# Candidate sets of two tiles in place of three, and a rare body as a loop, in a four-layer graph network kernel

## The chip, the cores and the metric

One Trainium2 chip; the same program runs on 8 cores, one graph signal (batch element) on each. The metric is the device time of the slowest core, in microseconds (us). Engines: PE is TensorE (PEld its weight loads), DVE VectorE, ACT ScalarE, POOL GpSimd, SP the engine that issues transfers.

## The reference, cut to what matters

```python
h = jnp.maximum(_layernorm(x), 0.0); x = x + _L0_gnn_ref(h, H, adj, ...)   # hypergraph layer
h = jnp.maximum(_layernorm(x), 0.0); x = x + _L1_gnn_ref(h, adj, ...)      # three steps of message passing
h = jnp.maximum(_layernorm(x), 0.0); x = x + _L2_gnn_ref(h, adj, ...)      # attention, 8 heads, then one
h = jnp.maximum(_layernorm(x), 0.0); x = x + _L3_gnn_ref(h, adj, W)        # normalised propagation

# layer 0: every node n weighs its hyperedges e
all_he = jax.nn.elu(beta[..., None] * h[:, None, :, :] + (1.0 - beta[..., None]) * agg[:, :, None, :])
logits2 = jnp.where(H[None, :, :] > 0, se[:, None, :], NEG)
coefs1 = jax.nn.softmax(logits2, axis=-1)
g = jnp.einsum('bne,benf->bnf', coefs1, all_he)

# layer 2, one head
def gat_layer(x, graph, W, b):
    h = x @ W
    s = jnp.einsum('bnd,bmd->bnm', h, h) * graph
    s = jnp.where(s == 0.0, NEG_INF, s)
    a = jax.nn.softmax(s, axis=2)
    return jnp.einsum('bnm,bmd->bnd', a, h) + b
```

x is 8 x 1024 x 64, adj 1024 x 1024 with 0 and 1 and a full diagonal, denser for nodes of low number; H is 1024 x 64, with few entries in a row.

## The kernel before

The 1024 nodes lie in 8 tiles of 128 partitions. The host orders the nodes so that 64 groups of 16 nodes carry about the same number of edges. All instructions are written out by hand for each engine, in the order in which it runs them, with semaphores between the engines; there is no scheduler.

**First layer.** Each node has up to `SLOTS` = 10 hyperedges in slots. `gathered(t)` (L589, 30 matmuls) fetches the edge features of tile t by a selection matrix, DVE and POOL blend them, ACT takes the exponential, `summed(tt)` (L648) adds the slots. If a node has more than 10 edges, a rare body runs once for each further slot: `more_tensor`, `more_scalar` and `more_vector` (from L367 on), called by `if_more` (L359 to L361), which compares a loaded flag and branches on each of PE, ACT and DVE. In the kernel before the body stands in the program 54 times, one for each k from 11 to 64. On PE the branch lies behind three filler matmuls (`unread`, L183) and ahead of `gathered(5)`, the reciprocal degrees (L633) and two adjacency products (L282); on DVE between the reciprocal at L999 and a memset (L1005) whose flag `summed(0)` waits for.

**Third layer, the gather.** For each group of 16 nodes only those other nodes matter that have an edge into the group. DVE marks them (`anyb`), PE numbers them by prefix sums (`pos`, L1116 and L1119) within each *set* of tiles, and `choose` (L1222) writes a 0/1 selection `Sel` with one column for each rank k up to the set's capacity `CAPS`. Sets and capacities before:

```python
SETS = ((0, 3), (3, 6), (6, 8))
CAPS = (47, 47, 34)
```

128 columns hold the candidates of a group. `distances(blk)` (L1264) applies `Sel` to the mask, blocks 0 to 3 before the head matrices (L1285), 4 to 7 after them. `gathered(u)` (L1318) then fetches the candidates' features, as three bf16 parts p1, p2, p3 of each value: for each of four octets (8 blocks of group pairs) and each set, 2 x 3 matmuls a tile, the two of a pair writing to the two halves of the partitions of one PSUM bank. Their moving operand has 8 x cap columns: 376 or 272. Bank u % 6 is used again by set u + 6, which waits until set u is copied to `Xc` (which lies over `adjT`): the copies alternate between ACT (L1452) and DVE (L1533). After each octet from the second on, PE transposes the candidates of the octet before (`neighbours_turned`, L1330), and ACT (L1456) and DVE (L1537) copy one bank each. DVE starts its copies only after `other_entries` (L276), eight passes over `adjT` that look for entries other than 0 and 1; `checked()` compares the number of candidates with the capacities. If any bound is broken, a general path of full attention runs on all engines after the result is written (L1993 on), and writes it again. `scores(0)` (L1346) comes after the last octet.

Of the kernel before, what the change touches and what calls it, by code (L numbers as in the profile page):

```python
# [13 lines left out]
E = 64  # L14
P = 128
# [13 lines left out]
BLOCKS = GROUPS // 2  # L29
SETS = ((0, 3), (3, 6), (6, 8))  # L30
CAPS = (47, 47, 34)
SET_AT = (0, 47, 94)
COLS = sum(CAPS)
# [52 lines left out]
def gnn_stack(nc, x, adj_t, adj_n, w0, w1, out):  # L86
# [18 lines left out]
    with life:  # L105
# [173 lines left out]
        def adjacency_product(dst, src, q):  # L279

            for par in range(2):
# [24 lines left out]
        mrow = sb("mrow", [1, 2, E], scope=l0)  # L306
        more = sb("more", [1, 1], scope=l0)
        hW, hWi = sb("hW", [P, T, F + 1], scope=l0), sb("hWi", [P, T, F], scope=l0)
        alT = sb("alT", [P, TT, P], scope=l0)
# [27 lines left out]
                        "b2 ind ind_out ind_pre ind_tanh gT pre tanh_g dif dif_tanh mixed back added stats")  # L337
        m_ = sems("more", "own chosen gathered small exp_small z exp_z done")
        ln0 = sems("ln0", LN)
# [23 lines left out]
        def more_flag(eng):  # L363
            eng.wait_ge(k_["flags"], 1)
            return eng.value_load(flags[0:1, 0:1])

        def more_tensor(eng):  # L367
            for i in range(E - SLOTS):
                eng.wait_ge(m_["chosen"], i + 1)
                for tt in range(TT):  # L370
                    for par in range(2):
                        for j in range(3):
                            mm = nc.tensor.matmul(got_more(par)[:, tt, :], selx[half(par), columns_of(tt)],
                                                  G[half(par), j, :], start=j == 0, stop=j == 2)
                mm.then_inc(m_["gathered"], 1)

        def more_scalar(eng):
            for i in range(E - SLOTS):
                eng.wait_ge(m_["small"], 2 * i + 2)
                nc.scalar.activation(xs2[:, :, :], xs2[:, :, :], ACT.Exp).then_inc(m_["exp_small"], 1)  # L380
                eng.wait_ge(m_["z"], 2 * i + 2)
                nc.scalar.activation(xe[:, :, :], xz[:, :, :], ACT.Exp, bias=neg_one[:, :]).then_inc(m_["exp_z"], 1)

        def more_vector(eng):
            st = Steps(eng, m_["own"])

            def per_f(col):
                return col[:, :].unsqueeze(2).to_broadcast([P, T, F])
            for i in range(E - SLOTS):
                k = SLOTS + i  # L390
                nc.vector.tensor_scalar(selx[:, :], rank[:, :], float(k + 1), None, ALU.is_equal)\
                    .then_inc(m_["chosen"], 1)
                eng.wait_ge(m_["gathered"], i + 1)
                for par in range(2):
# [8 lines left out]
                                                   got[:, :, 0:F], ALU.subtract))  # L403
                st.did(nc.vector.tensor_scalar(xvalid[:, :], cnt[:, :], float(k + 1), None, ALU.is_ge))
                st.wait()
                eng.wait_ge(m_["exp_small"], i + 1)
                st.did(nc.vector.tensor_scalar(xbeta[:, :], xs2[:, 0, :], 1.0, None, ALU.add))
# [10 lines left out]
                eng.wait_ge(m_["z"], 2 * i + 2)  # L418
                eng.wait_ge(m_["exp_z"], i + 1)
                st.did(nc.vector.scalar_tensor_tensor(xe[:, :, :], xe[:, :, :], 1.0, xz[:, :, :], ALU.min, ALU.max))  # L420
# [3 lines left out]
                st.did(nc.vector.tensor_tensor(extra[:, :, :], extra[:, :, :], xe[:, :, :], ALU.add))  # L424
                st.wait()

        with nc.Block() as block:
# [617 lines left out]
        picks = sb("picks", [P, T * N * 4], bf16, scope=l2)  # L1045
        Sel = picks[:, 0:T * 2 * OCTS * CAPS[0] * 8].rearrange("p (g c b) -> p g c b", c=CAPS[0], b=8)
        rep = sb("rep", [P, T, HEADS, ROWS], bf16, scope=l2)
# [25 lines left out]
        with ExitStack():  # L1073
# [105 lines left out]
            def _(eng):  # L1179
# [38 lines left out]

                def choose(ks, tiles):
                    of = pos[:, 0:tiles * GROUPS].rearrange("p (o b) -> p o b", b=8)  # L1220
                    for k in ks:
                        nc.vector.tensor_scalar(Sel[:, 0:tiles * 2 * OCTS, k, :], of, float(k + 1), None, ALU.is_equal)\  # L1222
# [28 lines left out]
        with ExitStack():  # L1251
            @block.tensor
            def _(eng):

                def distances(blk):
                    par, o = divmod(blk, OCTS)
                    for q in range(T):
                        s, cap = q // 3, CAPS[q // 3]
                        at = blk % 2 * 2 * COLS + 2 * SET_AT[s]
                        for j in range(4):  # L1260
                            b0 = 8 * o + 2 * j
                            g0 = (q * 2 + par) * OCTS + o
# [8 lines left out]
                eng.wait_ge(v_["chosen"], CAPS[0])  # L1271
                distances(0)
# [27 lines left out]
                def gathered(u):  # L1300
                    o, s = divmod(u, 3)
                    if u < 2:
# [19 lines left out]
                def neighbours_turned(v):  # L1322
                    if v % 2 == 0:
                        last = 3 * (v // 2) + 2
                        eng.wait_ge(q_["xc_s"], last // 2 + 1)
                        eng.wait_ge(q_["xc_v"], (last + 1) // 2)
# [82 lines left out]
            def gathered_to(u):  # L1409
                o, s = divmod(u, 3)  # L1410
                return Xc[:, 8 * o:8 * o + 8, SET_AT[s]:SET_AT[s] + CAPS[s]].rearrange("p b c -> p c b"), \
# [13 lines left out]
            def _(eng):  # L1425
# [62 lines left out]
            def _(eng):  # L1488
# [28 lines left out]
                def checked():  # L1517
                    eng.wait_ge(v_["g_sq"], 1)
                    st.did(nc.vector.tensor_reduce(bad[:, 0:1], pos[:, 0:SETS[2][0] * GROUPS], X, ALU.max))
                    st.did(nc.vector.tensor_reduce(bad[:, 4:5], pos[:, SETS[2][0] * GROUPS:], X, ALU.max))  # L1520
# [3 lines left out]
                    st.did(nc.vector.tensor_scalar(bad[:, 0:1], bad[:, 0:1], float(CAPS[0]), None, ALU.is_gt))  # L1524
                    st.did(nc.vector.tensor_scalar(bad[:, 4:5], bad[:, 4:5], float(CAPS[2]), None, ALU.is_gt))
# [716 lines left out]
```

## Time and profile before

| | |
|---|---|
| median of 3 runs | 253.29 us (253.16 to 253.46) |
| the profiled execution | 253.33 us |
| its span, slowest core (7) | 251.6 us |
| spans of the cores | 246.9 to 251.6 us |
| PE busy | 226.8 us (90%), 2469 matmuls |
| DVE busy | 168.5 us (67%) |
| ACT busy | 115.3 us (46%) |
| POOL busy | 33.9 us (13%) |

The span runs from the first to the last instruction of a core; the time of the execution holds what lies around it too. Busy shares are averages over stages with different limits, so a change in one stage is read from that stage: which wait ends last there. "issue" stands for idle time in which an engine waited for nothing that the profile shows. The granted clock is that of PE, as a share of 2.4 GHz.

### The profile page before, as it was taken

To read this page: it belongs to the slowest core of one execution; us is meant where nothing else is said; L and a number is where in the kernel's file an instruction comes from. 1 tells how busy PE (TensorE), PEld (TensorE's weight loads), DVE (VectorE), ACT (ScalarE), POOL (GpSimd) and SP (SyncE) were. 2 spreads that over 40 slices of the span, in tenths; PEclk is the share of its full clock that TensorE was granted. 3 is DMA by queue.
4 is the path that set the end of the run, shared out by engine and by line. 5 is a ranking of instruction groups with operands and counts; after the bars stand their busy time and mean duration, and the time that the engine had idled before them with its cause. 6 is when DMAs were issued, how large, how long until landed. Compare 5 with 4: busy or idle time off the path is not lost.

```text
span 251.6 us, 6725 instructions; the slowest of 8 cores (246.9 to 251.6 us)
## 1 busy us (share of the span) xinstructions
PE 226.8 (90%) x2469; PEld 156.6 (62%) x2469; DVE 168.5 (67%) x439; ACT 115.3 (46%) x307; POOL 33.9 (13%) x64
## 2 busy tenths in 40 slices
PE   7959998699987989999999998999899987999981
PEld 7746355486876656667487786777662334678530
DVE  3675858447945799935997367788737768847632
ACT  2521251205341952415433368999737537555100
POOL 5420328428506000000000000000000000000000
PEclk9999599689999999999999999999999999999999
DMA  6999000000000791000000000000029700000001
GB/s 154 302 332 332 29 4 10 5 1 3 4 0 0 122 182 35 0 3 3 0 4 3 3 0 1 3 3 1 4 76 297 297 0 0 5 0 3 0 0 51
DMA packets 2058, 14.28 MB, mean 57 GB/s; under 512 B 224, under 2 KB 224, under 8 KB 736
## 3 DMA queue, kind: packets, MB, share of 16 engines
q1 hardware_dynamic: 1872, 11.64, 14.3%
q0 software_dynamic: 144, 2.10, 4.6%
q8 instruction: 24, 0.39, 0.7%
q14 instruction: 18, 0.15, 0.2%
HBM read 15.57 MB, written 0.26 MB: 63 GB/s over the span
## 4 chain that ended last, share of the span: by engine, by line
PE 48%; DVE 12%; issue 5%; ACT 2%; DVEq 0%; ACTq 0%
PE ps L1318 6%; PE ps L1093 6%; DVE OT L1192 4%; PE ps L1666 3%; PE ps L1718 3%; PE ps L1675 3%; PE ps L282 3%; PE ps L1285 3%; PE ps L1363 3%; PE ps L1346 3%; PE ps L1707 2%; PE ps L183 2%; DVE picks L1868 2%; ACT adjM L1466 2%; PE ps L1698 2%
## 5 line engine op out<-in xcount | busy, mean ns | idle before, releaser
L183 PE MATMUL ps<-ones 128*128 128x128 f32 x176 | 25.4, 290 | 2.3 <-POOL ones L444 1.6
L183 PEld LDWEIGHTS ps<-ones 128*128 128x128 f32 x176 | 22.9, 203 | 4.4 <-issue 4.3
L1466 ACT ACTIVATE adjM<-ps,nmax 128x128 f32<-128x128 f32 x64 | 22.5, 375 | 0.0
L1093 PE MATMUL ps<-adjT,hn 128*64 128x256 f32 x192 | 21.6, 381 | 0.0
L1093 PEld LDWEIGHTS ps<-adjT,hn 128*64 128x64 f32 x192 | 13.4, 137 | 7.2 <-issue 0.7
L1318 PE MATMUL ps<-picks,p 128*64 128x376 bf16 (+1 forms) x192 | 14.8, 312 | 0.0
L480 POOL TENSOR_TENSOR dd<-dd,beta 128x640 f32<-128x640 f32 x8 | 10.9, 1370 | 21.9 <-DVE beta L931 12.4
L1466 ACT ACTIVATION_READ_ACCUMULATOR adjM<-ps,nmax 128x1 f32 x64 | 13.9, 217 | 0.0
L1854 DVE SCALAR_TENSOR_TENSOR picks<-picks 128x512 f32<-128x512 f32 x16 | 10.0, 686 | 5.0 <-ACT picks L1796 5.0
L1318 PEld LDWEIGHTS ps<-picks,p 128*64 128x64 bf16 x192 | 10.9, 110 | 3.5 <-issue 0.3
L1363 PE MATMUL ps<-ident,adjM 128*128 128x128 f32 x64 | 10.0, 279 | 3.2 <-DVE adjM L1549 3.2
L1796 ACT ACTIVATE picks<-ps,w_s 128x512 f32<-128x512 f32 x16 | 9.9, 692 | 6.3 <-PE ps L1675 4.0
L1541 DVE TENSOR_REDUCE nmax<-ps 128x4 f32<-128x512 f32 x16 | 10.9, 686 | 2.3 <-PE ps L1352 2.3
L487 POOL TENSOR_TENSOR ee<-ee,wgt 128x640 f32<-128x640 f32 x8 | 11.1, 1396 | 9.4 <-DVE ee L925 8.8
L1549 DVE TENSOR_TENSOR adjM<-adjM,rz 128x512 f32<-128x512 f32 x16 | 11.1, 692 | 1.7
L282 PE MATMUL ps<-adjT,hWi 128*64 128x512 f32 x32 | 11.9, 835 | 0.0
L1475 ACT ACTIVATE adjM<-ps 128x512 f32<-128x512 f32 x16 | 9.6, 599 | 3.4 <-PE ps L1363 3.3
L1807 ACT ACTIVATE picks<-picks,ntop 128x1024 f32<-128x1024 f32 x8 | 9.2, 1146 | 4.2 <-DVE ntop L1872 4.0
L589 PEld LDWEIGHTS ps<-G,sel 64*128 64x128 bf16 x240 | 7.6, 95 | 5.0 <-issue 4.9
L1868 DVE CUSTOM_DVE_ANT_0 picks<-ps,adj 128x1024 f32<-128x1024 f32 x8 | 9.8, 1224 | 1.2 <-DVE tick L1866 0.5
L648 PEld LDWEIGHTS ps<-ident,ee 128*64 128x64 f32 x160 | 9.8, 143 | 0.9 <-issue 0.6
L1707 PE MATMUL ps<-ident,picks 128*128 128x128 f32 x64 | 8.6, 278 | 1.8 <-DVE picks L1877 1.3
(330 smaller groups left out, 478.3 us busy)
## 6 DMA issues: line engine op xcount, KB each, us to landing
adjT<-adj_t SPq DMA_DIRECT2D x8, 1024.0 KB, 13.5
adj<-adj_n POOLq DMA_DIRECT2D x1, 2048.0 KB, 15.4
w_s<-w SPq DMA_DIRECT2D x1, 1701.0 KB, 22.9
w_s<-w SPq DMA_DIRECT2D x1, 704.5 KB, 7.7
w_s<-w SPq DMA_DIRECT2D x1, 257.0 KB, 2.9
xs<-x SPq DMA_DIRECT2D x1, 256.0 KB, 2.6
out<-adj SPq DMA_DIRECT2D x1, 256.0 KB, 2.9
```

What stands on the lines that cost most here:

```text
L183: nc.tensor.matmul(bank[b][:, 0:P], ones[:, :], ones[:, :], start=True, stop=True)
L282: mm = nc.tensor.matmul(dst[half(par), :], src[:, q, :], adjT[:, q, par * HALF:(par + 1) * HALF], start=q == 0, stop=q == T - 1)
L480: nc.gpsimd.tensor_tensor(dd[:, t % RING, :, :], dd[:, t % RING, :, :], beta[:, t, :].unsqueeze(2).to_broadcast([P, SLOTS, F]), ALU.mult)\
L487: nc.gpsimd.tensor_tensor(ee[:, t, :, :], ee[:, t, :, :], wgt[:, t, :].unsqueeze(2).to_broadcast([P, SLOTS, F]), ALU.mult)\
L1093: mm = nc.tensor.matmul(hid_in[a][half(par), :], hn[:, q, :], adjT[:, q, at:at + HALF // 2], start=False, stop=q == T - 1, skip_group_chec ...
L1318: mm = nc.tensor.matmul(bank[u % 6][half(par), 0:8 * cap], part[:, q, :], Sel[:, g0, 0:cap, :], start=q == q0 and j == 0, stop=q == q1 - 1 ...
L1363: mm = nc.tensor.transpose(bank[4 + par][:, i * P:(i + 1) * P], Pb[:, s % 2, par, i, :], ident[:, :])
L1466: nc.scalar.activation(Pb[:, s % 2, par, i, :], bank[2 * (s % 2) + par][:, i * COLS:(i + 1) * COLS], ACT.Exp, bias=top_g[:, s, par, i:i + ...
L1541: nc.vector.tensor_reduce(top_g[:, s, par, :], bank[2 * (s % 2) + par].rearrange("p (b c) -> p b c", b=WIDE), X, ALU.max, negate=True).the ...
L1549: nc.vector.tensor_tensor(Pb[:, s % 2, par, :, :], Pb[:, s % 2, par, :, :], rz[:, s, par, :].unsqueeze(2).to_broadcast([P, WIDE, COLS]), A ...
L1707: mm = nc.tensor.transpose(bank[4 + j // 4][:, j % 4 * P:(j % 4 + 1) * P], Po[:, t % 2, j * P:(j + 1) * P], ident[:, :])
L1868: nc.vector.tensor_tensor_reduce(U[:, t % 2, :], ps[:, b:b + 2, :].rearrange("p a n -> p (a n)"), adj16[:, t, :], 1.0, -3.0e38, ALU.mult, ...
```

## The change

The sets become four of two tiles, with capacities 31, 31, 31 and 35 (again 128 columns), and everything that runs over sets follows: selections, position sums, distances, gather matmuls (248 or 280 columns), copies (ACT sets 0 and 2 of every octet, DVE 1 and 3), and their semaphore counts. `scores(0)` waits for two more copies. The body for the rare slots becomes a loop of 54 rounds (`Fori`) with a counter in a tile (`slot`) and semaphores that are cleared in each round.

```diff
-SETS = ((0, 3), (3, 6), (6, 8))
-CAPS = (47, 47, 34)
-SET_AT = (0, 47, 94)
+SETS = ((0, 2), (2, 4), (4, 6), (6, 8))
+CAPS = (31, 31, 31, 35)
+SET_AT = (0, 31, 62, 93)
+CAP, CAP_LAST, SPLIT = CAPS[0], CAPS[-1], SETS[-1][0]
...
+        def passed(eng, sem, value):
+            eng.wait_ge(sem, value)
+            eng.sem_clear(sem)
         def more_tensor(eng):
-            for i in range(E - SLOTS):
-                eng.wait_ge(m_["chosen"], i + 1)
+            with eng.Fori(0, E - SLOTS):
+                passed(eng, m_["chosen"], 1)
...
         def more_scalar(eng):
-            for i in range(E - SLOTS):
-                eng.wait_ge(m_["small"], 2 * i + 2)
+            with eng.Fori(0, E - SLOTS):
+                passed(eng, m_["small"], 2)
...
         def more_vector(eng):
-            st = Steps(eng, m_["own"])
...
-            for i in range(E - SLOTS):
-                k = SLOTS + i
-                nc.vector.tensor_scalar(selx[:, :], rank[:, :], float(k + 1), None, ALU.is_equal)\
+            nc.vector.memset(slot[:, :], float(SLOTS + 1)).then_inc(m_["slot"], 1)
+            with eng.Fori(0, E - SLOTS):
+                st = Steps(eng, m_["own"])
+                passed(eng, m_["slot"], 1)
+                nc.vector.tensor_scalar(selx[:, :], rank[:, :], slot[:, :], None, ALU.is_equal)\
...
+                eng.sem_clear(m_["own"])
+                nc.vector.tensor_scalar(slot[:, :], slot[:, :], 1.0, None, ALU.add).then_inc(m_["slot"], 1)
...
-                def choose(ks, tiles):
-                    of = pos[:, 0:tiles * GROUPS].rearrange("p (o b) -> p o b", b=8)
+                def choose(ks, q0):
+                    of = pos[:, q0 * GROUPS:].rearrange("p (o b) -> p o b", b=8)
...
-                choose(range(CAPS[2]), T)
+                choose(range(CAP), 0)
                 v_out(2)
-                choose(range(CAPS[2], CAPS[0]), SETS[1][1])
+                choose(range(CAP, CAP_LAST), SPLIT)
...
-                        s, cap = q // 3, CAPS[q // 3]
+                        s, cap = q // 2, CAPS[q // 2]
...
                 for o in range(OCTS):
-                    for s in range(3):
-                        gathered(3 * o + s)
+                    for s in range(len(SETS)):
+                        gathered(len(SETS) * o + s)
...
                     if s == 0:
                         eng.wait_ge(v_["rep"], T)
+                        eng.wait_ge(q_["xc_s"], len(SETS) // 2 * OCTS - 1)
+                        eng.wait_ge(q_["xc_v"], len(SETS) // 2 * OCTS - 1)
...
-                    for u in range(3 * o + o % 2, 3 * o + 3, 2):
+                    for u in range(len(SETS) * o, len(SETS) * (o + 1), 2):
...
-                    for u in range(3 * o + 1 - o % 2, 3 * o + 3, 2):
+                    for u in range(len(SETS) * o + 1, len(SETS) * (o + 1), 2):
```

On PE at the rare branch of the first layer, before (G and selx belong to the rare body, G and sel to `gathered(5)`):

```order
L183 MATMUL ps<-ones 128x128 x3
L360 COMPARE_AND_BRANCH
L373 MATMUL ps<-G,selx 128x66 x1296
L360 UNCONDITIONAL_BRANCH
L585 UNCONDITIONAL_BRANCH
L589 MATMUL ps<-G,sel 128x64 x30
L633 MATMUL ps<-ident,rdeg 64x128 x8
```

and now:

```order
L184 MATMUL ps<-ones 128x128 x3
L362 COMPARE_AND_BRANCH
L375 UNCONDITIONAL_BRANCH
L372 ISA
L380 MATMUL ps<-G,selx 128x66 x24
L375 REGISTER_ALU
L375 COMPARE_AND_BRANCH
L362 UNCONDITIONAL_BRANCH
L595 UNCONDITIONAL_BRANCH
L599 MATMUL ps<-G,sel 128x64 x30
L643 MATMUL ps<-ident,rdeg 64x128 x8
```

What runs ahead of the branch and behind it is unchanged; between them stand 24 matmuls in place of 1296.

On DVE at the start of the gather, before: L276 is `other_entries`, L1519 to L1526 are `checked()`, "COPY adjT<-ps 128x47x8" is the copy of a gathered set to `Xc`, 128x512 that of a transposed bank:

```order
L276 SCALAR_TENSOR_TENSOR OT,odd_n<-adjT 128x1024 x3
L1533 COPY adjT<-ps 128x47x8
L1519 TENSOR_REDUCE bad<-pos 128x1
...
L1526 TENSOR_SCALAR bad<-bad 128x1
L1533 COPY adjT<-ps 128x47x8
L1533 COPY adjT<-ps 128x34x8
L1537 COPY adjT<-ps 128x512
L1533 COPY adjT<-ps 128x47x8
```

and now:

```order
L277 SCALAR_TENSOR_TENSOR OT,odd_n<-adjT 128x1024 x3
L1545 COPY adjT<-ps 128x31x8
L1545 COPY adjT<-ps 128x35x8
L1531 TENSOR_REDUCE bad<-pos 128x1
...
L1538 TENSOR_SCALAR bad<-bad 128x1
L1545 COPY adjT<-ps 128x31x8
L1545 COPY adjT<-ps 128x35x8
L1549 COPY adjT<-ps 128x512
```

DVE copies two sets of the first octet in place of one, both ahead of `checked()`, and two of every later octet.

## Rows read from the trace of the kernel before

**Rows 1.** View of cores: span of each, mean granted clock.
```profile
core 4: 249.3 us, clock 0.981
...
core 7: 251.6 us, clock 0.970
```
**Rows 2.** Page, part 2: PE's granted clock in 40 slices, core 7, in tenths.
```profile
PEclk9999599689999999999999999999999999999999
```
**Rows 3.** Chain of waits, core 7, 124 to 146 us: start, us, what.
```profile
124.64 2.69 PE ps L1264 x128
...
128.36 7.12 PE ps L1318 x96
135.48 1.02 PE ps L1330 x8
136.50 3.68 PE ps L1318 x48
...
145.91 0.30 PE ps L1346
```
**Rows 4.** Timeline of PE, core 7: start, us, instructions, [idle before <-releaser].
```profile
41.55 0.94 PE L183 MATMUL ps<-ones 128*128 128x128 f32 x6
43.14 1.05 PE L589 MATMUL ps<-G,sel 64*128 64x64 bf16 x30 [0.66 <-issue]
...
46.41 1.75 PE L633 MATMUL ps<-ident,rdeg 128*64 128x128 f32 x14 [1.97 <-issue]
...
54.46 1.06 PE L589 MATMUL ps<-G,sel 64*128 64x64 bf16 x30
```
**Rows 5.** Timeline of DVE, core 7.
```profile
43.15 0.20 DVE L999 RECIPROCAL rdeg<-rdeg 128x8 f32<-128x8 f32 x1
46.00 0.06 DVE L1005 MEMSET more<- 1x1 f32 x1 [2.65 <-issue]
```
**Rows 6.** View of source line L360, PE's sequencer: duration ns, start us.
```profile
L360 PEldq COMPARE_BRANCH  x1: 3848/3848/3848, 39.1 to 39.1; - x1
```
**Rows 7.** Page, part 3: a queue of instruction packets.
```profile
q8 instruction: 24, 0.39, 0.7%
```
**Rows 8.** View of windows, PE, cores 4 and 7: length, busy, clock, DMA share, GB/s.
```profile
core 4: us, PE busy (x), PEclk, DMA share, GB/s
46.40:52.40 6.00, 5.45 (x78) 1.00 0.02 5
...
core 7: us, PE busy (x), PEclk, DMA share, GB/s
46.40:52.40 6.00, 6.00 (x33) 0.50 0.02 4
```
**Rows 9.** Timeline of PE, core 4.
```profile
43.68 1.05 PE L589 MATMUL ps<-G,sel 64*128 64x64 bf16 x30 [0.56 <-issue]
...
46.95 0.98 PE L633 MATMUL ps<-ident,rdeg 128*64 128x128 f32 x14 [1.97 <-issue]
...
49.43 2.40 PE L648 MATMUL ps<-ident,ee 128*64 128x128 f32 x39
...
52.09 1.06 PE L589 MATMUL ps<-G,sel 64*128 64x64 bf16 x30
```
**Rows 10.** Groups by form, core 7, 111 to 152 us: DVE's copies: busy us, mean ns.
```profile
L1533 DVE COPY adjT<-ps 128x376 f32<-128x376 f32 x4 | 3.3, 813 | 3.3 <-PE ps L1318 3.2 <-DVE OT L276 0.2
...
L1533 DVE COPY adjT<-ps 128x272 f32<-128x272 f32 x2 | 1.3, 630 | 1.4 <-PE ps L1318 1.3
```
**Rows 11.** Timeline of DVE, core 7, start of the gather.
```profile
131.52 1.22 DVE L276 SCALAR_TENSOR_TENSOR OT<-adjT 128x1024 bf16<-128x1024 f32 x1
...
132.92 0.82 DVE L1533 COPY adjT<-ps 128x376 f32<-128x376 f32 x1 [0.17 <-DVE OT L276]
...
134.72 1.49 DVE L1533 COPY adjT<-ps 128x376 f32<-128x376 f32 x2
```
**Rows 12.** Timeline of PE, core 7, start of the second layer.
```profile
77.68 0.46 PE L1078 MATMUL ps<-w_s 128*128 128x128 f32 x2 [1.43 <-PEq L103]
```

More of the change, by code:

```diff
@@ L307, in gnn_stack @@
         more = sb("more", [1, 1], scope=l0)
+        slot = sb("slot", [P, 1], scope=l0)
         hW, hWi = sb("hW", [P, T, F + 1], scope=l0), sb("hWi", [P, T, F], scope=l0)
@@ L337, in gnn_stack @@
                         "b2 ind ind_out ind_pre ind_tanh gT pre tanh_g dif dif_tanh mixed back added stats")
-        m_ = sems("more", "own chosen gathered small exp_small z exp_z done")
+        m_ = sems("more", "own slot chosen gathered small exp_small z exp_z done")
         ln0 = sems("ln0", LN)
@@ L377, in more_scalar @@
         def more_scalar(eng):
-            for i in range(E - SLOTS):
-                eng.wait_ge(m_["small"], 2 * i + 2)
+            with eng.Fori(0, E - SLOTS):
+                passed(eng, m_["small"], 2)
                 nc.scalar.activation(xs2[:, :, :], xs2[:, :, :], ACT.Exp).then_inc(m_["exp_small"], 1)
-                eng.wait_ge(m_["z"], 2 * i + 2)
+                passed(eng, m_["z"], 2)
                 nc.scalar.activation(xe[:, :, :], xz[:, :, :], ACT.Exp, bias=neg_one[:, :]).then_inc(m_["exp_z"], 1)
         def more_vector(eng):
-            st = Steps(eng, m_["own"])
             def per_f(col):
                 return col[:, :].unsqueeze(2).to_broadcast([P, T, F])
-            for i in range(E - SLOTS):
-                k = SLOTS + i
-                nc.vector.tensor_scalar(selx[:, :], rank[:, :], float(k + 1), None, ALU.is_equal)\
+            nc.vector.memset(slot[:, :], float(SLOTS + 1)).then_inc(m_["slot"], 1)
[3 more added lines that the diff above has]
+                nc.vector.tensor_scalar(selx[:, :], rank[:, :], slot[:, :], None, ALU.is_equal)\
                     .then_inc(m_["chosen"], 1)
-                eng.wait_ge(m_["gathered"], i + 1)
+                st.did(nc.vector.tensor_scalar(xvalid[:, :], cnt[:, :], slot[:, :], None, ALU.is_ge))
+                passed(eng, m_["gathered"], 1)
                 for par in range(2):
@@ L403, in more_vector @@
                                                    got[:, :, 0:F], ALU.subtract))
-                st.did(nc.vector.tensor_scalar(xvalid[:, :], cnt[:, :], float(k + 1), None, ALU.is_ge))
                 st.wait()
-                eng.wait_ge(m_["exp_small"], i + 1)
+                passed(eng, m_["exp_small"], 1)
                 st.did(nc.vector.tensor_scalar(xbeta[:, :], xs2[:, 0, :], 1.0, None, ALU.add))
@@ L417, in more_vector @@
                                                    got_more(par)[:, :, 0:F], ALU.add, ALU.add).then_inc(m_["z"], 1)
-                eng.wait_ge(m_["z"], 2 * i + 2)
-                eng.wait_ge(m_["exp_z"], i + 1)
+                passed(eng, m_["exp_z"], 1)
                 st.did(nc.vector.scalar_tensor_tensor(xe[:, :, :], xe[:, :, :], 1.0, xz[:, :, :], ALU.min, ALU.max))
@@ L425, in more_vector @@
                 st.wait()
+                eng.sem_clear(m_["own"])
+                nc.vector.tensor_scalar(slot[:, :], slot[:, :], 1.0, None, ALU.add).then_inc(m_["slot"], 1)
+            passed(eng, m_["slot"], 1)
         with nc.Block() as block:
@@ L1045, in gnn_stack @@
         picks = sb("picks", [P, T * N * 4], bf16, scope=l2)
-        Sel = picks[:, 0:T * 2 * OCTS * CAPS[0] * 8].rearrange("p (g c b) -> p g c b", c=CAPS[0], b=8)
+        Sel = picks[:, 0:T * 2 * OCTS * CAP_LAST * 8].rearrange("p (g c b) -> p g c b", c=CAP_LAST, b=8)
         rep = sb("rep", [P, T, HEADS, ROWS], bf16, scope=l2)
@@ L1217, in _ @@
                 eng.wait_ge(v_["posm"], 1)
-                def choose(ks, tiles):
-                    of = pos[:, 0:tiles * GROUPS].rearrange("p (o b) -> p o b", b=8)
+                def choose(ks, q0):
+                    of = pos[:, q0 * GROUPS:].rearrange("p (o b) -> p o b", b=8)
                     for k in ks:
-                        nc.vector.tensor_scalar(Sel[:, 0:tiles * 2 * OCTS, k, :], of, float(k + 1), None, ALU.is_equal)\
+                        nc.vector.tensor_scalar(Sel[:, q0 * 2 * OCTS:, k, :], of, float(k + 1), None, ALU.is_equal)\
                             .then_inc(v_["chosen"], 1)
-                choose(range(CAPS[2]), T)
+                choose(range(CAP), 0)
                 v_out(2)
-                choose(range(CAPS[2], CAPS[0]), SETS[1][1])
+                choose(range(CAP, CAP_LAST), SPLIT)
                 nc.vector.tensor_tensor(xs[:, :, :], xs[:, :, :], w["b2_row"].unsqueeze(1).to_broadcast([P, T, F]),
@@ L1270, in _ @@
                 eng.wait_ge(v_["mask"], 2 * T)
-                eng.wait_ge(v_["chosen"], CAPS[0])
+                eng.wait_ge(v_["chosen"], CAP_LAST)
                 distances(0)
@@ L1300, in gathered @@
                 def gathered(u):
-                    o, s = divmod(u, 3)
+                    o, s = divmod(u, len(SETS))
                     if u < 2:
@@ L1323, in neighbours_turned @@
                     if v % 2 == 0:
-                        last = 3 * (v // 2) + 2
-                        eng.wait_ge(q_["xc_s"], last // 2 + 1)
-                        eng.wait_ge(q_["xc_v"], (last + 1) // 2)
+                        octet = v // 2 + 1
+                        eng.wait_ge(q_["xc_s"], len(SETS) // 2 * octet)
+                        eng.wait_ge(q_["xc_v"], len(SETS) // 2 * octet)
                     if v >= 2:
@@ L1409, in gathered_to @@
             def gathered_to(u):
-                o, s = divmod(u, 3)
+                o, s = divmod(u, len(SETS))
                 return Xc[:, 8 * o:8 * o + 8, SET_AT[s]:SET_AT[s] + CAPS[s]].rearrange("p b c -> p c b"), \
@@ L1518, in checked @@
                     eng.wait_ge(v_["g_sq"], 1)
-                    st.did(nc.vector.tensor_reduce(bad[:, 0:1], pos[:, 0:SETS[2][0] * GROUPS], X, ALU.max))
-                    st.did(nc.vector.tensor_reduce(bad[:, 4:5], pos[:, SETS[2][0] * GROUPS:], X, ALU.max))
+                    st.did(nc.vector.tensor_reduce(bad[:, 0:1], pos[:, 0:SPLIT * GROUPS], X, ALU.max))
+                    st.did(nc.vector.tensor_reduce(bad[:, 4:5], pos[:, SPLIT * GROUPS:], X, ALU.max))
                     st.did(nc.vector.tensor_reduce(bad[:, 1:2], odd_n[:, :], X, ALU.max))
@@ L1523, in checked @@
                     st.wait()
-                    st.did(nc.vector.tensor_scalar(bad[:, 0:1], bad[:, 0:1], float(CAPS[0]), None, ALU.is_gt))
-                    st.did(nc.vector.tensor_scalar(bad[:, 4:5], bad[:, 4:5], float(CAPS[2]), None, ALU.is_gt))
+                    st.did(nc.vector.tensor_scalar(bad[:, 0:1], bad[:, 0:1], float(CAP), None, ALU.is_gt))
+                    st.did(nc.vector.tensor_scalar(bad[:, 4:5], bad[:, 4:5], float(CAP_LAST), None, ALU.is_gt))
                     st.did(nc.vector.tensor_scalar(bad[:, 1:2], bad[:, 1:2], 0.0, None, ALU.is_gt))
```

## The prediction

> **What bounds the kernel now.** Eight cores run the same program, so I began with the view of cores: the slowest, core 7, spans 251.6 us, core 4 249.3 [rows 1]. The profiled execution took 253.33 us, so 1.73 us lie around the span; the median of the runs, 253.29, is the same within 0.04. Then the 40 slices of 6.3 us: TensorE's (PE's) granted clock is half in slice 5, sags in slices 8 and 9, and is full from the tenth on [rows 2]. The change touches two places, so I read the chain of waits over one and the timelines of PE and DVE over the other.
>
> *The gather of the third layer* (128.4 to 145.9 us, core 7). The chain is PE without a gap: 7.12 us for two octets of L1318, then 3.68 for each further one, with 1.02 us of transposes (L1330) after octets 1, 2 and 3, counted from 0 [rows 3]. Nothing waits for copies here.
>
> *The branch of the first layer* (42.5 to 54.5 us). PE stands idle 0.66 us before L589 and 1.97 us inside L633, both put down to "issue", so no semaphore held it [rows 4]. DVE stands 2.65 us after its branch [rows 5]. Both engines have just jumped over the rare body. PE's COMPARE_BRANCH, which its sequencer reaches ahead of the array, lasted 3848 ns [rows 6]. During such gaps instruction packets arrive (queue q8 moved 24 of them, 0.39 MB, so about 16 KB each [rows 7]). I read this as code at the far end of the jump being brought in, twice for PE: once for the target, once for the packet after it. After the gaps, core 7's clock is 0.50 from 46.4 to 52.4 us (1.2 GHz), while core 4, with as long a gap, keeps 1.00 [rows 8].
>
> **The change, part by part.**
>
> *1. The rare body becomes a loop.* It isn't executed before or after: no H row of the inputs has more than 9 entries, and the branch needs over 10. What changes is how far each engine jumps. PE skipped 1296 matmuls with as many weight loads and 54 waits, some 2650 instructions; now 24 with their loads and about ten more, some 60. The program executes 2469 matmuls and 2469 loads on PE, so a packet of the 24 holds at least 206 instructions (an estimate from these counts): the old jump crosses up to a dozen packets, the new one less than a third of one. Straight code shows no issue gap of this size, so the following packet is normally there in time. I take the cost after as zero; it is bounded by what the long jump costs now.
> The gap itself: core 7 0.66 + 1.97 = 2.63 us; core 4 0.56 + 1.97 = 2.53 [rows 4, 9].
> The clock after it: from the restart in L633 to the next L589, core 7 needs 54.46 - 46.41 = 8.05 us, core 4 52.09 - 46.95 = 5.14 [rows 4, 9]; the half clock costs core 7 2.91 us. If PE has no gap, I expect the drop to go as well. Core 7: -5.54, core 4: -2.53.
> Does something else then set the pace? DVE's gap of 2.65 disappears with PE's 2.63, so POOL and ACT, which wait on DVE and PE there, move earlier by the same amount. If only DVE's gap stayed, its flag for `summed(0)` (L1005, at 46.0) would come just as PE gets there: PE is free at 42.5, L589 takes 0.98 us, and L633 and L282 49.43 - 46.95 = 2.48 at full clock [rows 4, 9], which is 46.0. I price that at nothing.
> [...]
>
> *2. Gather matmuls (L1318).* The two halves of a pair run side by side, so count pairs. An octet was 18 pairs of 376 columns and 6 of 272: 8400 columns, 3.50 us at 2.4 GHz, against 3.56 to 3.68 in the chain [rows 3]: it is paced by columns. After: 18 of 248 and 6 of 280, 6144 columns, 2.56 us; with the same 0.07 us on top, 2.63. That is 0.94 us less per octet, 3.76 for four. Bound from below: no shorter pair than 272 columns is in the trace; were a pair never under 116 ns (that pair's time with the same overhead), an octet would take 2.8 us and four would save 3.1.
>
> *3. Copies out of PSUM.* Twelve become sixteen, half on ACT and half on DVE. DVE needs 813 ns for 376 and 630 for 272 [rows 10], 1.76 ns a column, so 0.59 us for 248. Two of them and a copy of 512 columns per octet (under 0.9 by the same slope) are 2.1 us against PE's 3.65: hidden. But not at the start. DVE is occupied by the L276 checks until 131.52 + 1.22 = 132.74 and makes its first copy at 132.92 [rows 11]. The bank ring has six places: set 7 waits for DVE's copy of set 1. Before, set 7 belonged to octet 2 (136.5 us). Now it is the last of octet 1: 128.36 + seven sets (4.5 us) puts PE there at 132.9, and the copy ends at 132.92 + 0.59 = 133.51, with the hand-over 133.6. A new wait of 0.7 us. Its successors: set 7 to 134.3, transposes 135.3, octet 2 and its transposes 139.0, octet 3 and its transposes 142.6, where 145.9 stood. Saved 3.3 us, not 3.76. The `checked()` group (1.1 us, the time between the first and the second copy in [rows 11] less the first copy) now sits after DVE's two first copies; sets 5 and 7 are copied by 136.3, before octet 2's transposes ask for them at 137.9.
>
> *4. Distances (L1264)* go from 94 and 68 columns to 62 and 70. The 128 matmuls before the gather take 2.69 us [rows 3], 84 ns for four. Were that half columns (two serial pairs of 94 are 78 ns), it would fall to about 1.9, 0.75 less; at the other end nothing. Both come to the same: PE would only reach set 7 earlier, and DVE's 132.92 doesn't move. Worth zero, bounded at -0.75.
>
> *5. The rest.* Selections: 31 full and 4 short operations in place of 34 and 13, less work on DVE in all, and PE's chain doesn't ask for them sooner: nothing. Position sums lose 192 columns on the chain, 0.08 us. Two more waits ahead of `scores(0)` ask for copies of octet 3's first sets, done some 2 us earlier: nothing.
>
> Sum against the profiled execution: core 7 251.6 - 5.5 - 3.3 - 0.1 = 242.7; core 4 249.3 - 2.5 - 3.3 - 0.1 = 243.4. The slowest counts: 243.4 + 1.73 = **245.1 us**.
>
> **Rivals.** A. *The fetch gap stays*, because any taken branch refetches, however near its target. For it: the profile holds no short forward jump to compare. Against: what fits the packets above. Then only the gather counts, 253.3 - 3.3 = 250.0.
> B. *The gap goes, a half-clock stretch doesn't.* The new idle time before set 7 (0.7 us, up to 1.5 if the distances shrink), or the first layer itself, could bring one on the slowest core. For it: after gaps in the branch the clock fell on some cores. Against: PE stood 1.43 us before L1078 at 77.7 and kept its clock [rows 2, 12]. Price as measured, 2.9: 248.0.
> C. *Slower*: the sets are too small. If any group of 16 nodes has a 32nd candidate in one of the first three sets, `checked()` raises the flag and every engine runs the general path after the result: 72 rounds of attention, each of at least six DVE passes over 1024 columns (1.22 us for one [rows 11]) plus exponentials and transposes, over 10 us a round, 700 us in all, some 960. It decides at the 32nd candidate. Counted from the inputs with the host's node order, the most are 27, 28, 27 and 33, against 31, 31, 31 and 35.
> D. *The gather gives less* (pairs never under 116 ns, or slower strided copies): 245.6 to 246, inside the forecast's own range.
>
> **The numbers.** The forecast with D 0.70 (own range 244.2 to 246.2), A 0.13, B 0.13, C 0.01, anything else 0.03. Low end: if a core like 7 and not one like 4 is slowest, 244.4, and the 0.75 of the distances not swallowed, 243.7. High end: B with the gather's lower bound and part of the first gap left, 249.0. A lies outside. A change under 0.2%, 0.5 us, can't be told from none: faster 0.97, same 0.01, slower 0.02.
>
> **What would show it.** No "issue" idle beside PE's first L589 and L633 behind the branch, a short COMPARE_BRANCH on PE, DVE's memset right behind its reciprocal; clock 1.00 from there to the end of the layer on all cores. Octets of some 2.6 us on the chain; one wait of PE on a DVE copy in the second octet; from the first L1318 to the end of the last gather transposes before `scores(0)` 14.2 to 15 us in place of 17.5. Wrong would be: PE idle 2 us behind the branch (A), clock 0.50 on the slowest core after 35 us (B), octets over 2.8 us (D), or copies of a later octet on the chain.

## The result, and the profile after

The changed kernel takes 245.95 us (median of 4 runs, 245.14 to 246.4); the kernel before, on the same chip, 253.22 (252.81 to 253.46). The ratio is 0.972, with a 95% interval of 0.968 to 0.976: faster by 7.3 us. The forecast was 245.1 us in a range from 243.7 to 249.0. The profiled execution took 246.4 us. In some executions the cores of one die show a lower clock and take longer (one of the kernel before took 255.69 us, with a clock of 0.952 to 0.966 on cores 4 to 7 for 0.973 to 0.982 on cores 0 to 3); every median and ratio here leaves such runs out.

The view of cores, after, where core 7 was the slowest before [rows 1]:

```profile
core 0: 241.5 us, clock 0.991
...
core 4: 243.1 us, clock 0.984
...
core 6: 244.9 us, clock 0.973
core 7: 242.5 us, clock 0.980
```

Core 6 is now the slowest. Lines have moved by one to some twelve: L360 is now L362, L589 L599, L633 L643, L648 L658, L1264 L1274, L1318 L1328, L1330 L1340, L1346 L1358, L1533 L1545. PE behind the rare branch, core 6, answers to [rows 4]:

```profile
43.23 0.94 PE L184 MATMUL ps<-ones 128*128 128x128 f32 x6
44.10 1.06 PE L599 MATMUL ps<-G,sel 64*128 64x64 bf16 x30
45.19 1.09 PE L643 MATMUL ps<-ident,rdeg 128*64 128x128 f32 x16
46.08 1.92 PE L283 MATMUL ps<-adjT,hWi 128*64 128x512 f32 x8
...
50.33 1.06 PE L599 MATMUL ps<-G,sel 64*128 64x64 bf16 x30
```

No row of this core has an idle time in brackets any more. From the six unread matmuls (L184) to the second L599 are 50.33 - 43.23 = 7.10 us, and 7.09 on core 4; before they were 54.46 - 41.55 = 12.91 on core 7 [rows 4] and 9.90 on core 4. PE's branch on core 6, in the view of its source line:

```profile
L362 PEldq COMPARE_BRANCH  x1: 245/245/245, 40.8 to 40.8; - x1
```

It took 245 ns where core 7's took 3848 [rows 6]. The program has a second far jump, at its end: there every engine jumps over the general path. It is unchanged, and on PE of the same core it still takes 3.3 us, beside the transfer of the result, which takes 2.9:

```profile
L2005 PEldq COMPARE_BRANCH  x1: 3321/3321/3321, 240.5 to 240.5; - x1
```

DVE's gap shrank from 2.65 us [rows 5] to 0.43, and nothing waits for that:

```profile
44.84 0.20 DVE L1009 RECIPROCAL rdeg<-rdeg 128x8 f32<-128x8 f32 x1
45.47 0.06 DVE L1015 MEMSET more<- 1x1 f32 x1 [0.43 <-issue]
```

Fewer instruction packets arrive, 22 for 24 [rows 7]:

```profile
q8 instruction: 22, 0.36, 0.6%
```

The view of transfers, cut to a stretch, shows when they start. Before, core 7, first from 39.1 to 43.1 us, which holds the branch, then from 43.1 to 46.4, where PE goes on in L633:

```profile
q8 instruction: 1, 0.02, 2.2%
```

```profile
q8 instruction: 1, 0.02, 2.5%
```

The first starts at 40.2 us and takes 1.4, the second at 43.8 and takes 1.3. The branch is over 1.4 us after the end of the first, and PE goes on in L633 1.3 us after the end of the second. On the eight cores these two distances are 1.4 to 1.6 and 1.3 to 1.6 us. After, core 6, from 40.8 to 46.7 us, no packet of q8 starts, only two of the other queue:

```profile
q14 instruction: 2, 0.02, 1.0%
```

On all eight cores the next one of q8 starts 5.5 us or more behind the branch.

The third layer's gather stands in PE's timeline, core 6. Each row is start, length, engine and line; what an engine waited for stands in brackets:

```profile
120.42 1.91 PE L1274 MATMUL ps<-picks,adjM 128*32 128x62 bf16 x115
122.83 0.41 PE L1274 MATMUL ps<-picks,adjM 128*32 128x62 bf16 x13 [0.50 <-issue]
123.17 1.09 PE L1302 MATMUL ps<-ident,dinv 128*64 128x128 f32 x16
124.09 4.70 PE L1328 MATMUL ps<-picks,p 128*64 128x248 bf16 x84
129.49 0.91 PE L1328 MATMUL ps<-picks,p 128*64 128x280 bf16 x12 [0.71 <-DVE adjT L1545]
```

and, from there on, in the chain of waits, which answers to [rows 3]:

```profile
127.37 1.24 DVE OT L277 x3
128.77 0.58 DVE adjT L1545
129.36 0.14 issue
129.49 0.91 PE ps L1328 x12
130.40 1.02 PE ps L1340 x8
131.43 2.74 PE ps L1328 x48
134.17 1.02 PE ps L1340 x8
135.19 2.74 PE ps L1328 x48
137.93 1.02 PE ps L1340 x8
138.95 1.09 PE ps L1358 x16
```

Two things are to be seen. An octet of L1328 takes 2.74 us where it took 3.68. And the chain now passes through DVE: it comes from the three checks of L277 and the copy of set 1 (L1545) to set 7's twelve matmuls, which wait for that copy's PSUM bank. That wait is 0.71 us on cores 1 and 6, 0.98 or 0.99 on 3 and 5, and 1.26 on the other four.

### The profile page after: what moved, and what is told of

Same layout as the page of the kernel before. It is cut to its first block, busy times and chain, and to the rows that moved or that the text cites. A ratio compares the mean times of both kernels' runs of the same rounds, so it can differ in the third digit from the quotient of the medians.

```text
span 244.9 us, 6726 instructions; the slowest of 8 cores (241.5 to 244.9 us)
## 1 busy us (share of the span) xinstructions
PE 220.9 (90%) x2468; PEld 154.3 (63%) x2469; DVE 166.8 (68%) x429; ACT 115.5 (47%) x309; POOL 33.9 (14%) x64
## 4 chain that ended last, share of the span: by engine, by line
PE 43%; DVE 14%; issue 8%; ACT 3%; DVEq 0%; ACTq 0%
PE ps L1103 6%; DVE OT L1202 4%; PE ps L1678 3%; PE ps L1730 3%; PE ps L1375 3%; PE ps L1687 3%; PE ps L283 3%; PE ps L1388 3%; PE ps L1358 3%; PE ps L1328 3%; PE ps L1719 3%; DVE picks L1880 2%; PE ps L184 2%; PE ps L1710 2%; DVE OT L277 2%
## 5 line engine op out<-in xcount | busy, mean ns | idle before, releaser
L184 PE MATMUL ps<-ones 128*128 128x128 f32 x176 | 27.3, 305 | 2.3 <-POOL ones L454 1.6
L184 PEld LDWEIGHTS ps<-ones 128*128 128x128 f32 x176 | 24.7, 217 | 4.4 <-issue 4.3
L1328 PE MATMUL ps<-picks,p 128*64 128x248 bf16 (+1 forms) x192 | 11.2, 273 | 0.7 <-DVE adjT L1545 0.7
L1328 PEld LDWEIGHTS ps<-picks,p 128*64 128x64 bf16 x192 | 10.2, 110 | 1.3 <-issue 1.3
L599 PEld LDWEIGHTS ps<-G,sel 64*128 64x128 bf16 x240 | 7.5, 94 | 4.4 <-issue 4.2
L1719 PEld LDWEIGHTS ps<-ident,picks 128*128 128x128 f32 x64 | 6.9, 141 | 5.4 <-issue 5.2
L1169 ACT ACTIVATE adjM<-adjT,far_col 128x512 bf16<-128x512 f32 x16 | 10.1, 710 | 0.0
```

The source lines that it names most:

```text
L184: nc.tensor.matmul(bank[b][:, 0:P], ones[:, :], ones[:, :], start=True, stop=True)
L1169: nc.scalar.activation(adjM[:, q, par * HALF:(par + 1) * HALF] .rearrange("p (b t r) -> p b t r", t=TT, b=BLOCKS), rows.rearrange("p (t b ...
L1328: mm = nc.tensor.matmul(bank[u % 6][half(par), 0:8 * cap], part[:, q, :], Sel[:, g0, 0:cap, :], start=q == q0 and j == 0, stop=q == q1 - 1 ...
L1719: mm = nc.tensor.transpose(bank[4 + j // 4][:, j % 4 * P:(j % 4 + 1) * P], Po[:, t % 2, j * P:(j + 1) * P], ident[:, :])
```

## The experiments

Beside "the branch and the sets add up" stood these questions: is the loop or only the shorter jump what pays; does the jump's cost grow with its length or come in steps; is set 7's wait real time; and do the early half-clock stretches come from PE's short waits.

**e1_loop: the kernel before with the loop alone.**
```diff
-            for i in range(E - SLOTS):
-                eng.wait_ge(m_["chosen"], i + 1)
+            with eng.Fori(0, E - SLOTS):
+                passed(eng, m_["chosen"], 1)
```


> The loop alone, with the three sets of before. Main theory (the far jump is paid in fetched code): PE's COMPARE_BRANCH falls from 3.8 us to about 0.25, the idle time of 0.5 and 2.0 us before PE's L589 and L633 goes, and with it the half clock after 43 us; the time falls by 4.5 us, to about 248.7, the gather staying at 17.5 us. Rival (the first layer is paced by something else and the saving comes from the gather): within 1 us of 253.2.

248.83 us (248.51 to 249.0), ratio 0.983 (0.979 to 0.986). PE's branch takes 236 or 245 ns on every core, there is no gap behind it, no core shows half clock from 42 to 52 us, and the gather is as before.

**e2_sets: the kernel before with the four sets alone**, its 54 rounds still unrolled.
```diff
-CAPS = (47, 47, 34)
+CAPS = (31, 31, 31, 35)
```


> The four sets alone, with the body unrolled 54 times. Main theory: PE idle 2.0 us in L633 as before, some cores at half clock after 43 us; from the first L1285 to scores(0) 25.6 us in place of 28.4; the time falls by 2.8 us, to about 250.4. Forecast as it stood: by 3.3, to 249.9. Rival (the sets bring everything): 246.

250.09 us, the median of nine runs (249.82 to 252.08), ratio 0.990 (0.986 to 0.993). PE's branch takes 3.4 to 3.9 us by core, here core 7:

```profile
L361 PEldq COMPARE_BRANCH  x1: 3517/3517/3517, 40.7 to 40.7; - x1
```

So the loop is worth 4.4 us and the sets 3.2, together 7.6 against 7.3 measured for both. They add up, within the spread of the runs.

**e3_r2 and e3_r12: the four sets with 2 or 12 unrolled rounds.**
```diff
-            with eng.Fori(0, E - SLOTS):
-                passed(eng, m_["chosen"], 1)
+            for i in range(2):
+                eng.wait_ge(m_["chosen"], i + 1)
```


> Four sets, and the rare body unrolled but only 2 rounds of it in the program (it leaves out rounds 3 to 54, of which the inputs run none). If the length of the jump is what is paid, not the loop: PE jumps some 100 instructions, no gap behind the branch, 245.9 as with the loop. Rival (every taken branch over unrolled code refetches, a loop somehow doesn't): gap of 2 us and 250.4.

> Four sets, 12 rounds unrolled (it leaves out rounds 13 to 54, none of which run): PE jumps some 590 instructions, over two packets of code. Length of the jump in packets: the gap is back in full, COMPARE_BRANCH of 3.6 us on PE, 250.4, like 54 rounds. Rival (the cost grows with the instructions skipped): a quarter of the gap, 247.

With 2 rounds 245.6 us (244.99 to 246.54), ratio 0.971 (0.967 to 0.976), as fast as with the loop. With 12 rounds 249.61, the median of three runs (248.82 to 250.06), ratio 0.987 (0.981 to 0.993): no difference from 54 rounds that these runs could tell. The branch on core 0, first with 2 rounds:

```profile
L361 PEldq COMPARE_BRANCH  x1: 245/245/245, 37.4 to 37.4; - x1
```

and with 12, with its second gap:

```profile
L361 PEldq COMPARE_BRANCH  x1: 3837/3837/3837, 38.5 to 38.5; - x1
```

```profile
42.47 1.05 PE L590 MATMUL ps<-G,sel 64*128 64x64 bf16 x30 [0.65 <-issue]
...
45.46 0.70 PE L634 MATMUL ps<-ident,rdeg 128*64 128x128 f32 x9 [1.36 <-issue]
```

The loop as such wins nothing; the short jump does.

**e8_r4 and e8_r7: 4 and 7 unrolled rounds**, one run each.


> Four sets and an unrolled rare body of 4 rounds (the rounds from 36 + 4 to 89 are left out; the inputs never need them), for where between 2 and 12 rounds the jump becomes long. A round is 48 instructions of TensorE (24 weight loads, 24 matmuls) and some waits. Theory (one step: the jump costs 245 ns while its target lies in code that has already been brought in, and 3.4 to 3.8 us beyond it, whatever the length): 245 ns here as with 2 rounds, if what is brought in ahead is some 200 instructions or more; else 3.4 to 3.8. Rival (the cost grows with the code jumped over): between, near 0.9 us.

> The same with 7 rounds (those from 36 + 7 on are left out), about 340 instructions of TensorE jumped over. Theory of one step: either 245 ns or 3.4 to 3.8 us, nothing between, and not short if 4 rounds were long; I take long. Rival (growing with the length): near 1.9 us.

246.07 and 247.13 us. PE's branch takes 1254 to 1894 ns by core with 4 rounds and 1214 to 1794 with 7. Neither of the two expectations is right: the cost does not grow with the length (4 and 7 rounds take the same), but there is a step between 245 ns and 3.4 to 3.9 us. Core 6, with 4 rounds:

```profile
L361 PEldq COMPARE_BRANCH  x1: 1254/1254/1254, 38.9 to 38.9; - x1
```

With 4 rounds nothing of it reaches PE's matmuls, since the sequencer runs ahead of them: on this core the branch is over at 40.2 us, and the L184 in front of it runs until 42.3. The second gap appears at 7 rounds, on four cores (0.21 to 0.49 us; core 5):

```profile
45.77 0.98 PE L634 MATMUL ps<-ident,rdeg 128*64 128x128 f32 x14 [0.49 <-issue]
```

These two kernels also show what DVE's gap is worth without PE's. With 7 rounds it stands where it stood before, ahead of the memset, with 2.6 to 2.9 us (core 5):

```profile
47.72 0.06 DVE L1006 MEMSET more<- 1x1 f32 x1 [2.88 <-issue]
```

PE's L649, the `summed(0)` that waits for this flag, comes no later behind L283 there than in the changed kernel, and on three cores it comes 0.07 to 0.19 us later. With 4 rounds the gap of 2.2 to 2.6 us stands behind the memset (core 7):

```profile
46.14 0.29 DVE L1008 TENSOR_SCALAR b_rep<-ones,w_s 128x128 f32<-128x128 f32 x1 [2.56 <-issue]
```

and PE feels 0.20 to 0.32 us of it on three cores, at its next L590:

```profile
48.77 1.05 PE L590 MATMUL ps<-G,sel 64*128 64x64 bf16 x30 [0.32 <-DVE zz L920]
```

**e5_after: the changed kernel again**, as the measure for the next three.


> The changed kernel again, word for word, beside the next three on one chip. All theories: 245.95 us again, give or take 0.5, and the wait of PE at set 7 (line 1328, x12) at 0.7 to 1.3 us by core.

245.81 us (245.66 to 246.28), ratio 0.971 (0.967 to 0.974). Set 7's wait is 1.26 us on six cores and 0.98 and 0.99 on the others.

**e4_early: DVE's copies of sets 1 and 3 ahead of the checks.**
```diff
-                for q in range(T // 2 + 1, T):
-                    other_entries(eng, odd, q, q_["odd_n"])
-                eng.wait_ge(q_["odd_n"], T)
+                other_entries(eng, odd, T // 2 + 1, q_["odd_n"])
+                eng.wait_ge(q_["odd_n"], T // 2)
...
+                        if o == 0:
+                            other_entries(eng, odd, T // 2 + 2 + u // 2, q_["odd_n"])
```


> The changed kernel with DVE's two copies of adjacency sets 1 and 3 moved ahead: set 1 is copied after one of the three remaining entries of odd tiles instead of after all three, set 3 after the second, and ScalarE waits for the last entry before its first copy. Theory (the gather is bound by TensorE once sets 5 and 7 are there, and set 7's wait of 0.7 to 1.3 us is on DVE's copy alone): the wait at set 7 is gone on every core, the gather is 0.7 to 1.2 us shorter, the time falls to 245.1 us (244.7 to 245.4). Rival 1 (the wait only moves, to the entries' own last part or to the distances, or to the vector work behind the gather): the same wait stands elsewhere between line 1295 and scores(0), time 245.9 as for the changed kernel. Rival 2 (the code delivery of 0.50 us in the distances, which now lies ahead of that wait, is paid instead): 0.5 less is won, 245.4 to 245.6.

244.42 us, the median of five runs (243.57 to 245.44), ratio 0.965 (0.960 to 0.970). Against the changed kernel beside it that is 1.4 us less, and each of its five runs is below each of that kernel's six: the fastest version here. On core 4 the two octets now pass in one piece:

```profile
119.99 2.26 PE L1274 MATMUL ps<-picks,adjM 128*32 128x62 bf16 x128
122.19 1.09 PE L1302 MATMUL ps<-ident,dinv 128*64 128x128 f32 x16
123.11 5.41 PE L1328 MATMUL ps<-picks,p 128*64 128x248 bf16 x96
128.45 1.09 PE L1340 MATMUL ps<-ident,adjT 128*128 128x128 f32 x8
```

The wait at set 7 is gone on all eight cores and no other took its place. From the first L1295 to the first L1358 three cores need 24.04 or 24.05 us and five 24.31 to 24.33, where all eight needed 25.49 to 25.50 with the wait. The five are those with an issue gap of 0.21 to 0.23 us in the distances; the rival of the code delivery is right for them as far as it goes, 0.3 us. The gain, 1.2 to 1.45, is a little over the 0.7 to 1.2 expected, and the time a little under the range given.

**e6_fill: more unread matmuls in two early waits of PE.**
```diff
-                unread(4, 7)
+                unread(7, 7)
                 eng.wait_ge(k_["alpha_max"], 1)
...
+                unread(2, 7)
                 eng.wait_ge(k_["top_row"], 1)
```


> The changed kernel with more of the matmuls whose result nobody reads in two early waits of TensorE in layer 0: 7 for 4 ahead of the transposition of the maxima, and 2 new ones ahead of the row of maxima (waits of 0.63 and 0.66 us on core 6). Theory (the slowest core's 0.96 us over the before kernel's core 7 at the start of the node sums is its two early stretches of halved clock, and these follow the idle time): on the cores where the stretch at 16 to 17 us is gone TensorE reaches the node sums (line 599 at 44.1 us on core 6) earlier by up to 1 us, spans of cores come closer together and the time falls by 0.3 to 1.0, to 245.0 to 245.6. Rival (where the clock halves is not set by these waits, or the stretches come at other places): the same stretches at 16 and 27 us on some core, time 245.9; if the fill matmuls themselves delay what follows, up to 0.4 more.

Not faster: 247.03 us, the median of five runs (245.81 to 249.0), ratio 0.976 (0.970 to 0.981). The half clock that began at 15 to 18 us on five cores of e5_after is on none. Core 6 has no early stretch at all; the columns of this view of windows are length, busy (count), clock, DMA share, GB/s:

```profile
core 6: us, PE busy (x), PEclk, DMA share, GB/s
14.00:20.00 6.00, 4.60 (x64) 1.00 0.98 329
20.00:27.00 7.00, 6.53 (x166) 1.00 0.83 282
27.00:34.00 7.00, 6.88 (x168) 1.00 0.01 4
```

But four cores still have 6.8 us of half clock from 25 to 27 us on, core 4 among them:

```profile
core 4: us, PE busy (x), PEclk, DMA share, GB/s
...
26.80:33.60 6.80, 6.79 (x25) 0.50 0.00 2
```

and the slowest core counts. The added matmuls also moved all later code of PE, and that cost something. Within the 80 short matmuls of L588 (now L589) e5_after has an issue gap of 0.19 us on two cores, with 8 of them behind it; here it is 0.32 to 0.88 us on five cores, with 18 behind it (core 5):

```profile
22.41 0.98 PE L589 MATMUL ps<-G,sel 64*128 64x3 bf16 x62 [0.38 <-DVE G L886]
24.27 0.40 PE L589 MATMUL ps<-G,sel 64*128 64x3 bf16 x18 [0.88 <-issue]
```

Besides, four cores end 6.3 to 6.7 us after their last group of PE's transposes starts, where e5_after needs 5.1 to 5.5. On these four the transfer of the result takes 4.4 to 4.7 us from issue to landing, on all cores of e5_after 2.8 to 3.5. That this comes from the fill is not shown: e3_r2, e3_r12 and e8_r7 have it too, on one or two cores.

**e7_both: e4_early and e6_fill together.**


> The two edits of the kernels before it together: copies of sets 1 and 3 earlier, and the added matmuls in layer 0. If both theories hold, 244.2 us (243.8 to 244.8); if only the copies matter, 245.1; if neither, 245.9.

246.18 us, the median of five runs (244.94 to 247.25), ratio 0.971 (0.966 to 0.976). The gather kept e4_early's gain (23.93 to 24.36 us), but the time is no better than the changed kernel's: seven cores have a gap of 0.33 to 0.88 us in L589, four the longer end, and two 10.2 us of half clock from 24.5 us on. The expected 244.2 was wrong, as the fill's theory was.

## Why the prediction was right, and where it missed

**The bound.** That PE's straight work sets the third layer's gather and the branch the first layer's pace held: e1_loop and e2_sets each move the time by what was read at its place.

**Part 1, the branch: right.** Forecast: 5.54 us less on a core like 7 and 2.53 on one like 4. Measured from L184 to the second L599: 5.81 and 2.81. The clock fell on no core between 42 and 52 us, so the stretch did go with the gap; e1_loop has neither, e2_sets both again (the gap on all cores, the stretch on five). A gap doesn't always bring a stretch: in e3_r12 all cores have the gap and one has the stretch. Rival A, that any taken branch refetches, is refuted by 245 ns in this kernel and in e3_r2, and the far jump at the end of the same kernels, still 3.3 us and more, shows that only the near one became cheap. The reading of [rows 4 to 7], that code is brought in twice during the jump, fits the packets of q8: on every core of before, one starts within the branch and one behind it, and PE goes on 1.3 to 1.6 us after the end of each. What a packet holds no view tells, so 206 instructions a packet stays an estimate. And the cost is three steps and not two: 245 ns for 2 rounds, 1.2 to 1.9 us for 4 and 7, 3.4 to 3.9 for 12 and 54. The packets of q8 differ in the same way. With 12 and 54 rounds one starts within the branch, 0.9 to 1.5 us after its start, and the branch is over 1.4 to 1.6 us after the packet's end; e3_r12, core 0, from 38.5 to 42.3 us, starting at 39.9:

```profile
q8 instruction: 1, 0.02, 1.6%
```

With 4 and 7 none starts within the branch. The last one starts 0.6 to 1.2 us ahead of it, and the branch is over 1.4 to 1.5 us after that one's end; e8_r4, core 6, from 37.8 to 38.9 us, where the branch begins:

```profile
q8 instruction: 1, 0.02, 5.4%
```

With 2 rounds and with the loop, such a packet ahead of the branch holds up nothing, and none follows within 5.5 us, where with 4 rounds or more the next starts 0.6 to 1.3 us behind the branch. I read this as a wait for a packet already on its way in the middle step, and for one more in the long one. That the rest of the code is there in time holds for the kernel before: of 24 packets on core 7, PE feels the two named. The view of waits has, beside L633 with 2.0 us and L589 with 0.7, only this one put down to "issue":

```profile
PE ps L1718 <- issue: 0.2, 1, 0.2
```

The rare body is only jumped over here, and unrolled it cost 4.4 us; how a body that is run compares, no run here shows.

DVE's gap is still 0.43 us. I had priced it at nothing even if the whole stayed. In e8_r7 the whole of it costs PE nothing to 0.19 us at the flag, in e8_r4, where it comes later, up to 0.32: nearly nothing.

**Part 2, the matmuls: right in the saving, low in the level.** The forecast took 0.94 us off an octet. Measured: 3.68 - 2.74 = 0.94, and in e4_early 7.12 for the first two [rows 3] became 5.24. The pace of the columns is shown by the two octets: 8400 - 6144 = 2256 columns less took 0.94 us less, 0.417 ns a column or 2.4 GHz. And the halves of a pair do run side by side: 48 matmuls in 2.74 us are 57 ns each, where 248 columns alone are 103. The level was mis-sized, 2.63 forecast and 2.74 measured, because I took the lower of two values in [rows 3] for the time on top of the columns: 6144 columns are 2.56 us, and 0.18 stands on top. Rival D, no pair under 116 ns, is out: e4_early's 5.24 us for 48 pairs are 109 ns a pair, the longer ones of 280 columns among them.

**Part 3, the copies: right in kind.** The new wait is at set 7, on DVE's copy of set 1, and stands 16.10 us behind the start of L1295 where the forecast's sum gives 16.07. The term was 3.3 us less and came out at 28.31 - 25.50 = 2.81: set 7 took 0.91 us for 0.7, two octets 0.11 more each, and the rest is hand-over. This is the step that was off by size. Two numbers beside it were misread, and nothing hung on them: by its own slope a copy of 512 columns is 1.05 us and not under 0.9 (the trace of before has 0.69), and `checked()` takes the 0.98 us left between the first two copies of [rows 11] and not 1.1. e4_early shows what the wait is worth: 1.2 to 1.45 us a core, 1.4 in the time. I had named it and let it stand.

**Part 4, the distances: right.** They could save up to 0.75 us and were worth nothing, since DVE sets set 7's start. The 128 matmuls take 2.69 us in the chain before [rows 3] and 2.19 in e4_early's, so they save 0.50 where code comes in time, and nothing on core 6, where a gap of 0.50 lies between them. Either way the stretch to L1358 is 25.49 to 25.50 on all eight cores: the gap and the wait add up, 0.50 + 0.71 or 0.22 + 0.99 or 0 + 1.26.

**The slowest core: missed by 1.0 us.** The forecast took a core like 4 as the slowest, which before reached L183 at 42.19 us after two early stretches of half clock of 3.4 us each. Core 6 comes to the same place at 43.23, after stretches of 3.4 and 6.8 us, in the view of windows:

```profile
core 6: us, PE busy (x), PEclk, DMA share, GB/s
16.80:20.20 3.40, 3.37 (x21) 0.50 1.00 338
20.20:27.10 6.90, 6.42 (x185) 0.99 0.87 305
27.10:33.90 6.80, 6.80 (x25) 0.50 0.00 0
```

The balance, core 7 before to core 6 after: it reaches L184 1.68 us later (43.23 for 41.55), takes 5.81 less over the branch, 2.81 less in the gather, and 0.25 more elsewhere: 251.6 - 6.7 = 244.9. Early stretches come and go by core and by run in all the kernels here, ahead of either place that the change touches: e1_loop, without the new sets, has this combination on cores 0 and 1. So they belong in such a sum as a spread over the cores, not as the value of one. Rival B priced one more half-clock stretch on the slowest core at 248.0, from set 7's wait or in the first layer, and gave half clock after 35 us as its sign. Core 6's extra stretch is in the first layer, but it ends at 33.9 us, and nothing that the change brought stands ahead of it. What I held against B was wrong in itself: with the same idle time of 1.43 us as in [rows 12], core 7 did lose its clock this time, at no cost to the slowest core:

```profile
72.20:75.60 3.40, 3.40 (x18) 0.50 0.43 58
```

Against the forecast's span of 243.4 the misses are +0.5 in the gather, +1.0 for the slowest core's start, +0.25 behind the gather and -0.3 at the branch, 1.5 in all: 244.9.

## What to carry to other kernels

A body that is never run can still cost an engine time when it is jumped over, in steps and not by its length: here nothing that could be told up to 4 rounds of 48 instructions, and 4.0 to 4.5 us at 12 and 54. So keep a rare body short, as a loop, and look at COMPARE_BRANCH on PE's sequencer and at "issue" idle right behind the branch. On DVE only the second tells: its COMPARE_BRANCH shows 72 ns before and after, and its gap stood behind it. Where the jump is taken beside something that ends later, there may be nothing to win: the one at the end is over at 243.8 us on core 6, and the transfer of the result, issued at 241.1, lands at 244.0. When a finer tiling moves a buffer's reuse earlier, look at who empties that buffer, and what it has in front of it: here two copies moved ahead of two checks gave 1.4 us more, on top of the 3.2 of the sets. And sum for more than one core: where the clock falls on some cores, the slowest of the next run is another.

## What the runs showed of the hardware that was not expected

*Code delivery in straight code.* Where PE's matmuls are very short (L1274: 128 in 2.26 us, some 18 ns each; L588: 80 of 3 columns), an issue gap of 0.2 to 0.9 us can stand between two of them with nothing to wait for. Its size changes by core and run, its place doesn't: it is fixed in the program. In the changed kernel 13 matmuls of L1274 follow it and 8 of L588; in e6_fill, whose five more unread matmuls stand as ten in the trace, 23 and 18 follow. The first of these in e6_fill, core 5:

```profile
119.97 1.79 PE L1275 MATMUL ps<-picks,adjM 128*32 128x62 bf16 x105
122.03 0.53 PE L1275 MATMUL ps<-picks,adjM 128*32 128x62 bf16 x23 [0.26 <-issue]
```

That these gaps are code delivery their fixed place speaks for, and the packets of q8: in the changed kernel, e5_after, e4_early and e6_fill each gap in these two lines ends 1.3 to 1.6 us after the end of one, as L633's of before does. For core 5 of e6_fill, whose 18 matmuls of L589 begin at 24.27 us behind 0.88 of idle time, it starts at 21.7 us and takes 1.0, here from 21.5 to 22.5 us:

```profile
q8 instruction: 1, 0.02, 6.5%
```

So a gap can be up to 0.88 us, and an edit far ahead can move one.

*The clock.* In e6_fill none of the eight cores shows half clock before 25 us, while five did in e5_after; the later stretch, from 25 to 27 us on, is on five cores where it was on four. Filling the waits took away the first kind and didn't free the slowest core.

*Code and data at the end.* In the twelve traces, of eight cores each, the transfer of the result takes 2.7 to 3.6 us from issue to landing on 83 cores and 4.4 to 5.0 on 13. On the same 13 PE's far jump over the general path, taken beside it, lasts 4.7 to 5.4 us, on the others 3.3 to 4.1. So the two go together; which of them holds up the other, no run here shows.
